# Pixels loaded and projected by halves of the tokens, constants table in two parts, attention and expert weights issued later

### What does this kernel compute?

```python
# x: (64, 3, 96, 96) f32; patches of 16x16, 36 tokens an image, D = 256
h = einsum('bnf,df->bnd', patches(x), tok_W) + tok_b          # f = 3*16*16 = 768
h = h + attn(layernorm(h), w_qkv, w_out, b_out)               # 16 heads of 16, rotary q and k
h = h + moe_attn(layernorm(h))

def moe_attn(x):
    r = relu(layernorm(x @ rW1.T + rb1) * ln_g + ln_b)        # router, hidden size 128
    tp, ti = top_k(softmax(r @ rW2.T + rb2), 2)               # gates of 2 of 8 experts, normalized
    return sum(g[e] * (attention(x; qW[e], kW[e], vW[e], biases) @ oW[e].T + ob[e]) for e in range(8))
```

### Which lines change?

The pixels are loaded by halves of the tokens: the three groups of chunks for the first half, then two groups of three chunks for the second half, on the same queue and with semaphores of their own. A row of a group was one contiguous run of 1152, 2304 or 3456 bytes in each partition; each chunk is now a run of 576 bytes. Chunk 0 of the second half is projected with the rest of that half, no longer ahead. The mean of the first half waits behind the second half's first group, and its variance behind the second group. The table's columns are reordered and loaded in two parts: the first (401 of 750 columns) behind the patch weights, the second behind the attention weights. SyncE issues the attention weights, and all after them, only when all patch weights and the first half's pixels have landed. The masked query biases are made later on VectorE, and the router's first product waits for the second part of the table.

```diff
--- before.py
+++ after.py
@@ -54,14 +54,14 @@
 
 CONSTS = {}
 _at = 0
-for _n, _w in (("ident", P), ("negdiag", T), ("xmask", 2), ("ones_slot", 32), ("same_slot", P), ("cos", T), ("sin", T),
-               ("iota", NE), ("eps", 1),
-
-               ("tok_b", KC), ("b_out", KC), ("rvec", 3), ("rW1", KC * RH), ("rW2", NE), ("rb2", NE), ("qkv_bias", NE * 3 * KC),
+for _n, _w in (("tok_b", KC), ("eps", 1), ("ident", P), ("cos", T), ("sin", T), ("xmask", 2), ("same_slot", P), ("negdiag", T), ("ones_slot", 32),
+
+               ("b_out", KC), ("qkv_bias", NE * 3 * KC), ("rvec", 3), ("rW1", KC * RH), ("rW2", NE), ("rb2", NE), ("iota", NE),
                ("o_bias", NE * KC)):
     CONSTS[_n] = (_at, _at + _w)
     _at += _w
 CW = _at
+CE = CONSTS["b_out"][0]
 
 
 def constants(parameters):
@@ -177,7 +177,7 @@
         bank = [*proj, mxb[:, 0], mxb[:, 1], scb[:, 0], scb[:, 1], *valb]
 
         S = {n: ctx.enter_context(nc.semaphore(n)) for n in (
-            "table_loaded w_rope_loaded w_attn_loaded tiles_ready consts_ready "
+            "table_loaded late_table_loaded w_rope_loaded w_attn_loaded tiles_ready consts_ready "
             "patch_done h_ready mean_done centered squared var_done std_ready rstd_ready diag_ready rep_done normed "
             "rope_done rope_sines rope_a_made rope_b_made rope_ready "
             "w_hi_ready w_lo_ready x_hi_ready x_lo_ready wo_hi_ready wo_lo_ready o_hi_ready o_lo_ready "
@@ -187,6 +187,8 @@
             "r_done r_ready rmean_done rcentered rsquared rvar_done rvar_kept root_step rdiag_ready rrep_done r_normed r_relu "
             "logit_done gstep gexp top_ready gates_step gates_ready gtr_done gtr_copied gate_stored gate_loaded first_gated last_sums half_kept half_gated half_added out_stored").split()}
         TOK_GROUPS = ((0, 1), (1, 3), (3, FC))
+        PIX_GROUPS = ((0, FC // 2), (FC // 2, FC))
+        pix_loaded = [ctx.enter_context(nc.semaphore(f"pix_loaded{c}")) for c in range(len(PIX_GROUPS))]
         tok_loaded = [ctx.enter_context(nc.semaphore(f"tok_loaded{c}")) for c in range(len(TOK_GROUPS))]
         wx_loaded = [ctx.enter_context(nc.semaphore(f"wx_loaded{e}")) for e in range(NE)]
         wo_loaded = [ctx.enter_context(nc.semaphore(f"wo_loaded{e}")) for e in range(NE)]
@@ -253,9 +255,12 @@
 
             for k, (lo, hi) in enumerate(TOK_GROUPS):
                 load(tokw[:, lo:hi], tokW[:, lo:hi], tok_loaded[k])
-            load(ct[:], table, S["table_loaded"])
+            load(ct[:, 0:CE], table[:, 0:CE], S["table_loaded"])
+            for loaded in tok_loaded:
+                sp.wait_ge(loaded, 32)
             load(w1[:, 0:2], w_attn[:, 0:2], S["w_rope_loaded"])
             load(w1[:, 2:4], w_attn[:, 2:4], S["w_attn_loaded"])
+            load(ct[:, CE:CW], table[:, CE:CW], S["late_table_loaded"])
 
             def load_qkv(e):
 
@@ -546,6 +551,7 @@
 
 
             def router_hidden():
+                wait(("late_table_loaded", 16))
                 product(bank[7][:, 0:TOK], [(rw1[:, c], xn[:, c]) for c in range(KC)]).then_inc(S["r_done"], 1)
 
             def router_mean():
@@ -597,16 +603,17 @@
 
             for k, (lo, hi) in enumerate(TOK_GROUPS):
                 pe.wait_ge(tok_loaded[k], 32)
-                for u in range(UNITS if k == 0 else 1):
-                    for m in range(KC):
-                        add_patches(u, m, lo, hi)
-            lo, hi = TOK_GROUPS[1]
-            add_patches(1, 0, lo, hi)
+                for m in range(KC):
+                    add_patches(0, m, lo, hi)
+            mid = PIX_GROUPS[0][1]
+            pe.wait_ge(pix_loaded[0], 16)
+            add_patches(1, 0, 0, mid)
             mean(0, 0)
-            add_patches(1, 0, hi, FC)
-            add_patches(1, 1, lo, hi)
+            pe.wait_ge(pix_loaded[1], 16)
+            add_patches(1, 0, mid, FC)
+            add_patches(1, 1, 0, mid)
             variance(0, 0)
-            add_patches(1, 1, hi, FC)
+            add_patches(1, 1, mid, FC)
 
             wait(("h_ready", KC + 1))
             replicate(0, 0)
@@ -663,7 +670,9 @@
 
 
             for k, (lo, hi) in enumerate(TOK_GROUPS):
-                act.dma_start(xpix[:, lo:hi], pixels[:, lo:hi]).then_inc(tok_loaded[k], 16)
+                act.dma_start(xpix[:, lo:hi, half(0)], pixels[:, lo:hi, half(0)]).then_inc(tok_loaded[k], 16)
+            for k, (lo, hi) in enumerate(PIX_GROUPS):
+                act.dma_start(xpix[:, lo:hi, half(1)], pixels[:, lo:hi, half(1)]).then_inc(pix_loaded[k], 16)
 
             act.wait_ge(S["consts_ready"], 1)
             act_f(unused[:], mean_d[0:1, 0:1], ACT.Sqrt)
@@ -880,8 +889,6 @@
             v.memset(ones[:], 1.0).then_inc(S["consts_ready"], 1)
             dve.wait_ge(S["table_loaded"], 16)
             v.tensor_copy(same_slot[:], const("same_slot")).then_inc(S["tiles_ready"], 1)
-            v.tensor_tensor(qbm[:], bias[:, :, 0].unsqueeze(2).to_broadcast([P, NE, 2, KC]),
-                            xmask.unsqueeze(1).unsqueeze(3).to_broadcast([P, NE, 2, KC]), ALU.mult).then_inc(S["bias_masked"], 1)
 
             on_chunks = lambda a: a.unsqueeze(1).to_broadcast([P, KC, HALF])
 
@@ -1147,6 +1154,9 @@
             reduce_max(0, 3)
             normalize(0, 1)
 
+            dve.wait_ge(S["late_table_loaded"], 16)
+            v.tensor_tensor(qbm[:], bias[:, :, 0].unsqueeze(2).to_broadcast([P, NE, 2, KC]),
+                            xmask.unsqueeze(1).unsqueeze(3).to_broadcast([P, NE, 2, KC]), ALU.mult).then_inc(S["bias_masked"], 1)
             add_first(0)
             center(1, 0)
             invert_sums(0, 2)
```

### Where does the old version spend its time?

One profiled execution on the slowest core, in us unless ns is written; L12 is line 12 of the kernel. 1 busy time (PEld: TensorE's weight loads), 2 busy tenths in 40 slices (PEclk: granted clock), 3 DMA queues, 4 the chain that ended last, 5 costly groups with the idle time before them and its releaser, 6 DMA issues.

```text
span 200.9 us, 8950 instructions; the slowest of 8 cores (193.8 to 200.9 us)
## 1 busy us (share of the span) xinstructions
PE 174.8 (87%) x3938; PEld 141.7 (71%) x3938; DVE 137.7 (69%) x305; ACT 115.1 (57%) x245; POOL 112.9 (56%) x137
## 2 busy tenths in 40 slices
PE   6689987789789698899967959998999999998991
PEld 5679865568688577587755748876887688886670
DVE  0003776456434649797997748995998978999872
ACT  2012753845667468987673717966786775871220
POOL 8200355720221126675782747999996988882922
PEclk9999996999969979999996999999999999999998
DMA  6999600000000050212100723203132001000002
GB/s 120 248 327 329 224 0 3 5 5 0 3 0 3 0 160 3 55 55 57 43 16 9 236 104 109 77 34 108 55 108 55 3 3 55 8 3 3 3 3 59
DMA packets 6053, 13.54 MB, mean 67 GB/s; under 512 B 1144, under 2 KB 1664, under 8 KB 5888
## 3 DMA queue, kind: packets, MB, share of 16 engines
q1 hardware_dynamic: 5584, 12.09, 19.8%
q10 hardware_dynamic: 432, 0.88, 1.8%
HBM read 12.67 MB, written 0.30 MB: 65 GB/s over the span
## 4 chain that ended last, share of the span: by engine, by line
PE 60%; DVE 11%; POOL 9%; issue 6%; ACT 6%; DMA 5%; ACTq 1%; POOLq 0%; DVEq 0%
PE proj L314 24%; PE scb L456 7%; PE valb L486 5%; DMA xpix<-in_pixels 5%; POOL maxdiag L1236 4%; PE scb L446 4%; PE valb L474 4%; PE proj L386 4%; PE mxb L435 4%; ACT VP L755 2%; POOL h L1213 2%; DVE rowmax L943 2%; PE proj L589 2%; DVE rsum L956 2%; PE valb L589 1%
## 5 line engine op out<-in xcount | busy, mean ns | idle before, releaser
L1236 POOL TENSOR_TENSOR maxdiag<-rowmax,ct 128x288 bf16<-128x288 f32 x72 | 47.8, 684 | 58.9 <-DVE rowmax L943 58.5
L943 DVE TENSOR_REDUCE rowmax<-mxb 128x8 f32<-128x288 f32 x72 | 29.6, 452 | 19.4 <-PE mxb L435 19.1
L956 DVE RECIPROCAL rsum<-valb 128x144 f32<-128x144 f32 x35 | 36.8, 1051 | 4.1 <-PE valb L474 3.8
L764 ACT ACTIVATE probs<-scb 128x576 f32<-128x576 f32 x36 | 23.5, 654 | 26.9 <-PE scb L456 26.8
L314 PE MATMUL proj<-x_hi,w_hi 128*128 128x288 f32 x84 | 27.6, 328 | 4.7 <-DVE gatesT L1127 2.7
L934 DVE TENSOR_SCALAR KM<-kf,ct 128x288 bf16<-128x288 f32 x36 | 23.8, 701 | 6.1 <-ACT kf L702 5.3
L1227 POOL TENSOR_TENSOR w_lo<-wx,w_hi 128x512 fp32r<-128x512 f32 x21 | 26.5, 1278 | 0.2 <-ACT w_hi L735 0.2
L456 PE MATMUL scb<-QM,kf 32*36 32x72 f32 x1152 | 25.4, 228 | 0.0
L314 PE MATMUL proj<-x_lo,w_hi 128*128 128x288 f32 x84 | 24.9, 297 | 0.0
L314 PE MATMUL proj<-x_hi,w_lo 128*128 128x288 f32 x84 | 24.8, 295 | 0.0
L314 PEld LDWEIGHTS proj<-x_hi,w_hi 128*128 128x128 f32 x84 | 15.7, 187 | 10.7 <-issue 4.6
(11 more groups left out here) (162 smaller groups left out, 316.9 us busy)
## 6 DMA issues: line engine op xcount, KB each, us to landing
wx<-in_wqkv SPq DMA_DIRECT2D x15, 256.0 KB, 2.7
wx<-in_wqkv SPq DMA_DIRECT2D x3, 768.0 KB, 15.8
wo<-in_wout SPq DMA_DIRECT2D x8, 256.0 KB, 3.5
gate_all<-gate_dram SPq DMA_DIRECT2D x1, 1152.0 KB, 8.7
w<-in_w_attn SPq DMA_DIRECT2D x2, 512.0 KB, 11.9
xpix<-in_pixels ACTq DMA_DIRECT2D x1, 432.0 KB, 9.7
tokw<-in_tok_W SPq DMA_DIRECT2D x1, 384.0 KB, 8.3
ct<-in_table SPq DMA_DIRECT2D x1, 375.0 KB, 10.2
```

The costliest lines, as they stand in the source:

```text
L764: act_f(probs[:, k % 2].rearrange("p c h t -> p c (h t)"), scb[:, :, 0:NH * T], ACT.Exp, scale=HD ** -0.5)\
L943: v.tensor_reduce(rowmax[:, k % 2, c], mxb[:, c, 0:NH * T].rearrange("p (h t) -> p h t", t=T), AX, ALU.max)\
L956: v.reciprocal(rsum[:, k % 2], (bank[2] if at_end else valb[k % 2])[:, HT:2 * HT]).then_inc(S["rsum_ready"], 1)
L1236: g_.tensor_tensor(maxdiag[:, k % 2, c], rowmax[:, k % 2, c].unsqueeze(2).to_broadcast([P, NH, T]), const("negdiag").unsqueeze(1).to_broad ...
```

### What were the times without the change?

| what | before |
|---|---|
| median of 3 runs | 203.82 us |
| the profiled execution: its own time | 202.81 us |
| its span on the slowest core | 200.9 us |
| spans of the 8 cores | 193.8 to 200.9 us |
| TensorE busy (share of the span) | 174.8 us (87%) |
| VectorE busy | 137.7 us (69%) |
| ScalarE busy | 115.1 us (57%) |
| GpSimd busy | 112.9 us (56%) |
| share of the chain that ended last: TensorE, DMA | 60%, 5% |
| DMA rate, 3.5 to 5.0 us, 5.0 to 6.5 us | 151, 138 GB/s |
| DMA rate, 6.5 to 8.0 us, 8.0 to 9.5 us, 9.5 to 11.4 us | 247, 311, 390 GB/s |
| the table is first read by VectorE at | 12.33 us |
| the first rotary projection starts at | 19.72 us |

### What was expected?

TensorE's chain, waiting for the last pixels in the first 20 us, was taken to bound the kernel. 1.2 us gained at the start less 0.5 us of added work gave about 0.7 us faster: 203.1 us, range 200.9 to 205.8.

### What happened to the run time?

The edit cost 0.66% of the run time.

| | before | changed | ratio, 95% interval |
|---|---|---|---|
| first timing, medians | 203.82 us | 205.40 us (204.24 to 205.68) | 1.0066 [1.0036, 1.0097] |
| second timing | 205.22 us | 205.90 us | 1.0037 [1.0005, 1.0069] |

The change makes the kernel slower, by 0.4 to 0.7%; 203.1 us, a little faster, was forecast. The profiled execution took 204.24 us, with a span of 202.3 us on its slowest core. The ratios count only executions in which no die's cores run over 1% longer than the other's at a lower clock; the first profile of the changed kernel is not among these (cores 4 to 7 at a median of 202.1 us, cores 0 to 3 at 197.5), the second one is.

The account below looks back on a forecast made before the run.

Parts of the forecast that it names:

- The start and the sum at the front: First 20 us: first-half patches start at 10.2 us instead of 11.4, 1.2 us gained less 0.5 added, about 0.7 us faster.
- the added work: Front: chunk 0 of the second half, four records, leaves idle time and joins TensorE's run, costing 0.5 us.
- the pixels stop being last and the patch weights become so: Front: the last patch weights, landing near 10.0 us, replace the pixels as what TensorE's start waits for.
- holding the other weights back helps little: Front: weights already stood behind the patch weights in their queue, so the hold gains little before 10 us.
- splitting the pixels is what lets TensorE start: Front: first-half work can start with the patch weights and 432 KB of pixels in, instead of 864 KB.
- whose time passes on to the end almost in full: First 20 us to the end: time gained there shortens the kernel almost fully, since TensorE's chain runs on.
- The strongest way to the other side: Pixel loads: 576-byte runs cost 0.12 us, the second half's take 5.8 us, TensorE waits; 206.5 us; over 1% slower, 0.21.

### Why was the prediction wrong?

**The start and the sum at the front: right in size, wrong in reason.** The prediction put the first half's start at 10.2 us instead of 11.4 and took 0.5 us off for the second half's chunk 0, 0.7 us in all. The traces show TensorE's last group of first-half patches starting at 9.95 instead of 11.42 us on the slowest core (9.8 and 10.0 instead of 11.1 on the median core), the added work at 0.24 us within the run it joins (12 records in 1.47 us instead of 10 in 1.23) beside two more records ahead of the mean, and the first deviation of the layernorm replicated 0.8 to 1.0 us earlier on the median core. So the size of the front's gain came out about as forecast, in part by luck: the added work cost half of what was put down for it, and two of the reasons were wrong.

The prediction said that the pixels stop being last and the patch weights become so. They did not: in the changed kernel the last patch weights landed at 7.7 us on the median core (9.4 before) and the first half's last pixels at 9.8. And it said that holding the other weights back helps little, and that splitting the pixels is what lets TensorE start. With the pixels loaded whole, and only the hold (SyncE's wait ahead of the attention weights) and the short table kept, the last group started at 10.2 us on the median core, and at 9.92 on the slowest, almost as early as with the halves. The deviation was replicated at 16.9 us on the median core, 1.5 us earlier than before and 0.5 to 0.7 earlier than with the halves, and the kernel took 203.71 us, 0.9958 [0.9926, 0.999] of the kernel before. In the kernel before, the queue of the weights still moved 0.80 MB from 8.5 to 11.4 us, beside 0.27 MB of pixels; with the hold and whole pixels it moved 0.22 (slowest cores). The halves save little: the second half's pixels follow closely, landing at 11.0 us on the median core, 1.2 us behind the first half's.

What the prediction put at nothing at the front is the clock. Until TensorE's granted clock rises to 1.00 a record of patches takes 0.27 us, behind it 0.12, and the last such rise comes at 15.2 us before, 13.8 and 13.9 changed, and 13.0 with the pixels loaded whole (median cores). In the two traces of the changed kernel the ten cores that had it by 14.0 us needed 6.6 to 8.0 us from the last group to the replication, the six that had it later 8.2 to 8.6. Why it rises when it does in each kernel is open; each has one or two traces.

**The step that failed: "whose time passes on to the end almost in full".** The prediction followed the chain to 20 us and carried 0.7 us over 180 us unchanged. Call the nine attention steps 0 to 8. By the first exponential of step 3 the median core was at 95.5 and 96.2 us in two records, against 96.0 before: in the second nothing was left. Stretches at half clock took part of it: from step 0 to step 1 a core needs 24.4 or 24.5 us, or about 25.5 with one of them, and five cores of eight had 25.5 to 25.6 in that second record, where one had 25.3 before. Then from step 3 to step 4 the median core lost 4.6 to 4.9 us: 21.1 us before, 25.7 and 26.0 after. These are single executions, and that of the kernel before was a good one; over the executions of the second timing the mean core was 1.0 us slower, in spite of a front 0.8 us earlier, so that some 2 us are lost behind the front. With the pixels loaded whole the step does hold on the mean core: a replication 1.5 us earlier left it 1.3 us faster (198.3 us against 199.6), and the slowest core 0.4%.

**The main cause of the measured outcome.** It is the stage with the gate broadcast, where the changed kernel gives back more than it gained. There the router's gates, stored to DRAM, are copied to all 128 partitions by one transfer of 1152 KB. It takes 8.7 us before and 10.3 after on the slowest cores. A packet of 16 KB of the instruction queue, by its timing TensorE's next block of code, started only at the transfer's end, 15.6 us after the one before it. TensorE stood idle for up to 4.4 us in one record of the changed kernel and 4.7 in the other, against at most 2.5 before. Then it worked at a granted clock of 0.50 on five cores of eight in each record (on core 7 of the second, 0.53 from 119.4 to 123.0 us), and on none before. These five took 25.6 to 26.6 us from step 3 to step 4, the other three 20.7 to 23.8, and all cores of the kernel before 20.3 to 23.1.

With the broadcast cut to an eighth in both kernels the loss is gone. The changed kernel took 199.94 us and the kernel before 199.71: ratios to the uncut kernel before of 0.9767 [0.9723, 0.981] and 0.9757 [0.9719, 0.9796], which these intervals can't tell apart. The mean of the eight cores tells more: with the whole broadcast the changed kernel was 1.0 us slower (201.1 against 200.1, standard error 0.4), with the short one 0.7 us faster (195.8 against 196.5, standard error 0.2). So some 1.7 us hang on the broadcast, and without them the front's gain comes out on the mean core, though not on the slowest. That the wait is for code is read from the rows of the instruction queue, not tried: no run moved the block alone.

**Which part of the change brings it on: the halves.** Without them the kernel takes 0.9958 of the kernel before, with them 1.0066 and 1.0037, a difference of 0.8 to 1.1%, while the front accounts for 0.5 to 0.7 us, 0.3%. The rest, by the records, is in the stretch from step 3 to 4, 23.0 us on the median core without the halves, 25.7 and 26.0 with them; the stretch at half clock behind the broadcast is on three cores without the halves and on five with them. Why a broadcast 90 us later should mind is not settled. What the records offer is that the cores come to it closer together. Ordered by how far apart they were at the gates, counted from each core's own start, the six records with the whole broadcast show mean packets of 432 ns (4.2 us apart, the kernel before), 512 (3.3, halves packed as one run each), 491 (2.9, pixels loaded whole), 610 (2.8, weights not held back), 624 (2.3) and 702 (1.0, the changed kernel twice). Eight cores that read at the same time may hinder one another; the Trainium skill, "HBM Reference", section "Specifications (TRN2)", says that the two cores of a pair share their memory's bandwidth, and no run here shows that by itself. The traces don't say when the cores start against each other, and no run set their distance on purpose, so this is argued, and it stays open.

**The strongest way to the other side was the wrong one.** The prediction feared that a run of 576 bytes costs 0.12 us and named 206.5 us. It took 0.04 us beside the patch weights, in proportion to its bytes (a packet of 2.4 KB took 0.18), and packing each half's runs into one brought the start forward by only 0.3 us. The danger of small packets is another: without the hold on the weights the same pixels moved about one packet for each packet of weights, 0.35 MB beside 2.70 MB in 8.6 us, landed near 21 us instead of 11, and the kernel took 213.76 us, 4.4% [3.8%, 5.0%] over the kernel before. The hold, which the prediction thought worth little, is what the halves can't do without.

### What carries over to other kernels?

A gain at the front reaches the end only if no later stage sets the time of the slowest core: look through the stages for a place where a large transfer, a wait of TensorE and a fallen clock come together, and price it on all cores, not on one. When a load is cut into smaller runs, ask what stands beside it on the DMA engines; small packets are cheap alone and starve beside large ones. Of a change with three parts, time the parts: here the hold and the short table together gave 0.4%, and the halves took 0.8 to 1.1%.

### What did the runs show of the hardware?

- In a broadcast from one row in DRAM to 128 partitions, a packet of 9216 bytes took 403 to 550 ns by core in the kernel before and 640 to 894 ns in the second record of the changed kernel: the same transfer at the same place in the program.
- A packet of 16 KB of the instruction queue came only at that transfer's end (116.1 us, after one at 100.5), TensorE resumed 2.2 to 2.7 us after it in 18 of 19 cases in which it had been idle, and the idle time was up to 4.7 us.
- TensorE's f32 records on 128 by 144 tiles took 0.27 us ahead of the clock's rise at the front and 0.12 us behind it (slowest core of the changed kernel).
- Cutting 1152 KB to 144 KB, off the front and off most of the arithmetic, made the kernel before 2.4% faster, more than any part of the change moved it while the weights were held back.
